# Two picked features gathered in the first step, six tables used whole, and six picks of the next step placed ahead of the second products

## The diff under test

The first step gathers two of the ten picked features (19 gathers a tile for 17) and picks eight; of the later steps only step 4 gathers one more than 17, where steps 3, 4 and 5 did. The number of gathers stays 278 and that of picks 77. Six tables are used whole in the first step, not seven; the tables go to other staging places, so that the first eight need no wait, and the tables of the two gathered features are loaded last. Six picks of step 1 stand ahead of tile 1's products, not four. SyncE loads the bottom rows of the first weights (`load_w1_bottom`) after it has read tile 0's scratch, where it did so right behind the tables, and the last of the three chunks of pair weights after it has written tile 1's scratch, where all three followed tile 0's reads.

```diff
--- before.py
+++ after.py
@@ -40,22 +40,30 @@
 PARTS = [(0, 112), (112, PICK_PART)]
 PICKED = [f for f in range(FEATURES) if ROWS[f] == PICK_ROWS][:NP]
-GATHERED_TOO = range(3, 6)
-GATHERED = [f for f in range(FEATURES) if f not in PICKED] + PICKED[:1]
-SLOTS = GATHERED + PICKED[1:]
+TOO = 2
+GATHERED_TOO = range(4, 5)
+GATHERED = [f for f in range(FEATURES) if f not in PICKED] + PICKED[:TOO]
+SLOTS = GATHERED + PICKED[TOO:]
 NG = len(GATHERED)
+def gathered_too(s):
+    return TOO if s == 0 else 1 if s in GATHERED_TOO else 0
 def gathers(tile):
-    return NG if tile // TILES in GATHERED_TOO else NG - 1
+    return NG - TOO + gathered_too(tile // TILES)
 def picks_of(s):
-    return range(1 if s in GATHERED_TOO else 0, NP)
-AHEAD = 4
+    return [*range(TOO, NP), *range(TOO)] if s == 1 else [*range(gathered_too(s), NP)]
+def ahead(s):
+    return 6 if s == 1 else 4
 def slot(tile):
@@ -69,21 +77,23 @@
 PASSES = [(0, 0), (1, 0), (0, 1)]
 STAGES = 8
-STAGE = [3, 4, 5, 6, 0, 1, 0, 2, 7, 0]
-WHOLE = [0, 1, 2, 3, 5, 7, 8]
-SPLIT_ORDER = [0, 1, 4, 6, 9, 5, 7, 2, 3, 8]
+STAGE = [3, 4, 3, 4, 5, 6, 0, 7, 1, 2]
+LOAD_ORDER = [*range(TOO, NP), *range(TOO)]
+WHOLE = [2, 3, 4, 5, 7, 9]
+SPLIT_ORDER = [2, 3, 6, 8, 9, 4, 0, 1, 5, 7]
 SPLITS = {n: place + 1 for place, n in enumerate(SPLIT_ORDER)}
-FIRST_HIGH = 0
-HIGHS_BEHIND = [[1], [2], [4], [3], [6], [5], [9], [7], [8], []]
-HIGHS = {n: place + 1 for place, n in enumerate([FIRST_HIGH] + sum(HIGHS_BEHIND, []))}
+FIRST_HIGH = 2
+HIGHS_BEHIND = {2: [3], 3: [4], 4: [6], 5: [5], 6: [8], 7: [9], 8: [0], 9: [1, 7]}
+HIGHS = {n: place + 1 for place, n in enumerate([FIRST_HIGH] + sum(HIGHS_BEHIND.values(), []))}
 WARM_UP = 24
 PIDS_RING = 4
-FIRST_PIDS = range(PIDS_RING, NP)
+FIRST_PICKS = NP - TOO
+FIRST_PIDS = range(PIDS_RING, FIRST_PICKS)
 ONEHOT_RING = 13
 QUADS = 4
@@ -148,13 +158,16 @@
     t = TILES * s
-    p, q = picks(s), picks(s + 1)[:AHEAD]
+    p, q = picks(s), picks(s + 1)[:ahead(s + 1)]
     a, b = turns(t), turns(t + 1)
     if s == 0:
-        return (p[:4] + a[:2] + p[4:6] + a[2:3] + p[6:8] + a[3:4] + p[8:9] + a[4:] + p[9:] + b[:1] + prods_of(t)
-                + q[:1] + b[1:2] + q[1:2] + b[2:3] + q[2:3] + b[3:4] + b[4:] + q[3:] + prods_of(t + 1))
-    p, l1, l2 = p[AHEAD:], h1(s - 1), h2(s - 2)
-    first = p[:3] + a[:2] + p[3:-1] + a[2:4] + l2[:1] + a[4:] + p[-1:] + l2[1:]
+        return (p[:4] + a[:2] + p[4:5] + a[2:3] + p[5:6] + a[3:4] + p[6:7] + a[4:] + p[7:] + b[:1] + prods_of(t)
+                + q[:1] + b[1:2] + q[1:2] + b[2:3] + q[2:4] + b[3:4] + q[4:5] + b[4:] + q[5:] + prods_of(t + 1))
+    p, l1, l2 = p[ahead(s):], h1(s - 1), h2(s - 2)
+    if s == 1:
+        first = p[:2] + a[:2] + p[2:] + a[2:]
+    else:
+        first = p[:3] + a[:2] + p[3:-1] + a[2:4] + l2[:1] + a[4:] + p[-1:] + l2[1:]
     first += prods_of(t)[:2] + y(s - 2) + prods_of(t)[2:]
     if s < STEPS - 1:
         return (first + q[:1] + l1[:1] + q[1:2] + b[:2] + l1[1:2] + q[2:3] + l1[2:3] + b[2:4] + l1[3:] + b[4:]
@@ -216,7 +229,7 @@
         hid2 = sb("hid2", [128, NC2, UNIT], fp32)
         weighted = hid2[:, 0, :]
         y_sb = hid2[0:1, 1, :]
-        first_pids = [(x1[:, n, :] if n < KC1 else hid2[:, n - KC1, :]).bitcast(i32) for n in range(len(FIRST_PIDS))]
+        first_pids = [x1[:, n, :].bitcast(i32) for n in range(len(FIRST_PIDS))]
         ones = sb("ones", [128, 128], fp32)
         ident = sb("ident", [128, 128], fp32)
         row_id_i = sb("row_id_i", [128, PICK_CHUNKS], i32)
@@ -283,7 +296,7 @@
         y_stored = sem("y_stored")
         def wait_table(queue, n):
-            loads = sum(STAGE[m] == STAGE[n] for m in range(n + 1))
+            loads = sum(STAGE[m] == STAGE[n] for m in LOAD_ORDER[:LOAD_ORDER.index(n) + 1])
             queue.wait_ge(table_loaded[STAGE[n]], 16 * len(PARTS) * loads)
         def wait_splits(queue, stages):
@@ -369,17 +382,21 @@
                                  ).then_inc(table_loaded[STAGE[n]], 16)
             sp.dma_start(gids[:, 0, :], gather_ids[:, 0, :]).then_inc(gids_loaded, 16)
-            for n in range(NP):
-                here_before = [SPLITS[m] for m in range(n) if STAGE[m] == STAGE[n]]
-                if here_before:
-                    sp.wait_ge(low_ready, max(here_before))
+            for place, n in enumerate(LOAD_ORDER):
+                for m in LOAD_ORDER[:place]:
+                    if STAGE[m] == STAGE[n]:
+                        sp.wait_ge(low_ready, SPLITS[m])
+                        if m in WHOLE:
+                            sp.wait_ge(shared_full, PLACE["pick", 0, m] + 1)
                 load_table(n)
-                if n == 1:
+                if place == 1:
                     sp.dma_start(gids[:, 1:, :], gather_ids[:, 1:, :]).then_inc(later_gids_loaded, 16)
-            wait_splits(sp, in_hid1)
-            sp.dma_start(w1_staged[0], w_bottom[0, :, :]).then_inc(w1_loaded[0], 16)
-            sp.dma_start(w1_staged[1], w_bottom[1, :, :]).then_inc(w1_loaded[1], 16)
+            def load_w1_bottom():
+                wait_splits(sp, in_hid1)
+                sp.dma_start(w1_staged[0], w_bottom[0, :, :]).then_inc(w1_loaded[0], 16)
+                sp.dma_start(w1_staged[1], w_bottom[1, :, :]).then_inc(w1_loaded[1], 16)
             def load_w1_pairs(c):
@@ -410,14 +427,17 @@
                             sp.wait_ge(x1_split, unit)
                         else:
-                            sp.wait_ge(onehot_ready, NP * PICK_CHUNKS)
+                            sp.wait_ge(onehot_ready, FIRST_PICKS * PICK_CHUNKS)
                         sp.dma_start(x1[:, 0, :], bottom_t[unit, :, :]).then_inc(bottom_loaded, 16)
+                    if tile == 1:
+                        load_w1_pairs(2)
                     wait_written(sp, tile)
                     if unit < LAST_UNIT:
                         for c in range(CHUNKS):
                             read_scratch(sp, tile, c, pairs_loaded)
                         if tile == 0:
-                            for c in range(CHUNKS):
+                            load_w1_bottom()
+                            for c in range(2):
                                 load_w1_pairs(c)
                     else:
                         for c in range(CHUNKS):
@@ -455,14 +475,14 @@
                     act.wait_ge(weights_loaded, 16 * WEIGHT_LOADS)
                     act.wait_ge(w1_split, KC1)
                 if what == "pick":
-                    if (s, n) == PICKS[NP]:
+                    if (s, n) == PICKS[FIRST_PICKS]:
                         wait_splits(act, in_features)
                     second = slot(TILES * s + 1)
-                    dst = features[:, 0:second + 1:second, :, NG - 1 + n, :]
+                    dst = features[:, 0:second + 1:second, :, NG - TOO + n, :]
                     nc.scalar.copy(dst, bank[:, 0:STEP].rearrange("d (g t m) -> d t m g", g=QUADS, t=TILES)
                                    ).then_inc(shared_free, 1)
-                    if NP <= PICK_PLACE[s, n] + PIDS_RING < len(PICKS):
+                    if FIRST_PICKS <= PICK_PLACE[s, n] + PIDS_RING < len(PICKS):
                         load_pids(PICK_PLACE[s, n] + PIDS_RING)
                 elif what == "h1":
                     nc.scalar.activation(hid1[:, n, :], bank[:, 0:UNIT], ACT.Relu,
@@ -525,12 +545,12 @@
                             wait_written(act, ALL_TILES - 1)
                             read_scratch(act, ALL_TILES - 1, 2, last_pairs_loaded[UNIT_TILES - 1][2])
                         if item[:2] == ("pick", 0):
-                            for g in [FIRST_PIDS[:3], FIRST_PIDS[3:]][item[2]] if item[2] < 2 else []:
-                                load_pids(g)
+                            if item[2] == TOO:
+                                for g in FIRST_PIDS:
+                                    load_pids(g)
                             for n in HIGHS_BEHIND[item[2]]:
                                 high_half(n)
-                        if item == ("pick", 1, 1):
+                        if item == ("pick", 1, NP - 1):
                             load_weights()
         @block.vector
@@ -623,32 +643,32 @@
                     for n in picks_of(s)[first:last]:
                         make_onehots(s, n)
-            make_onehots(0, 0)
-            make_onehots(0, 1)
-            low_half(0)
             make_onehots(0, 2)
-            low_half(1)
             make_onehots(0, 3)
-            for n in range(4, NP):
+            low_half(2)
+            make_onehots(0, 4)
+            low_half(3)
+            for n in range(5, NP):
                 if n not in WHOLE:
                     low_half(n)
                 make_onehots(0, n)
-            for n in SPLIT_ORDER[5:]:
+            for n in (9, 4, 0, 1):
                 low_half(n)
-            make_step_onehots(1, 0, 1)
-            split_w1([0])
-            make_step_onehots(1, 1, AHEAD)
-            split_w1([1])
-            make_step_onehots(1, AHEAD, AHEAD + 1)
-            split_w1([2])
```

(17 more changed lines are left out.)

## What the kernel has to compute

```python
e = jnp.stack([tbl_f[ids[:, f]] for f in range(27)], axis=1)      # tables of 1000, 1250, 12500 or 125000 rows
interactions = jnp.einsum('bfd,bgd->bfg', e, e).reshape(B, 27 * 27)
z = jnp.concatenate([r_bottom_mlp_out, interactions[:, TRIL_IDX]], axis=1)
h = jnp.concatenate([z, r_bottom_mlp_out], axis=1)                # 128 + 351 + 128 columns
h = jnp.maximum(h @ W_top1 + b_top1, 0.0)                         # 607 x 512
h = jnp.maximum(h @ W_top2 + b_top2, 0.0)                         # 512 x 256
y = h @ W_top3                                                    # 256 x 1
```

## Baseline

| | |
|---|---|
| time, median of 3 runs | 389.74 us (389.26 to 391.26) |
| profiled execution: time, span | 390.32 us, 388.5 us |
| TensorE busy | 375.3 us (97%), 3088 matmuls |
| VectorE busy | 234.2 us (60%) |
| ScalarE busy | 158.6 us (41%) |
| GpSimd busy | 271.2 us (70%) |
| gathers on GpSimd | 278, 267.9 us, and 81.7 us of issue between them |
| matmuls of picks from halves, TensorE | 1120, 148.5 us |
| transposes of gathered rows, TensorE | 278, 38.8 us |
| granted TensorE clock | 1.00 in every stretch |

### Its profile

One profiled execution on the slowest core, in us unless ns is written; L12 is line 12 of the kernel. 1 busy time (PEld: TensorE's weight loads), 2 busy tenths in 40 slices (PEclk: granted clock), 3 DMA queues, 4 the chain that ended last, 5 costly groups with the idle time before them and its releaser, 6 DMA issues.

```text
span 388.5 us, 8107 instructions
## 1 busy us (share of the span) xinstructions
PE 375.3 (97%) x3088; PEld 362.0 (93%) x3088; DVE 234.2 (60%) x720; ACT 158.6 (41%) x289; POOL 271.2 (70%) x289
## 2 busy tenths in 40 slices
PE   6799999899999999999999999999999999999987
PEld 6698999789999999999999999999999999999876
DVE  2599993996449754657446773757447763760120
ACT  2244534134443343344444334434443434435522
POOL 6777777777777777777777777777777777774020
PEclk9999999999999999999999999999999999999999
DMA  6987368553527245443526353453537254431220
GB/s 169 276 231 200 84 173 217 152 108 81 143 72 164 78 129 101 108 124 68 154 69 155 74 145 89 122 107 96 126 76 165 70 136 93 121 74 49 57 57 3
DMA packets 50234, 45.80 MB, mean 118 GB/s; under 512 B 30635, under 2 KB 42176, under 8 KB 50196
## 3 DMA queue, kind: packets, MB, share of 16 engines
q0 software_dynamic: 9024, 18.48, 19.7%
q1 hardware_dynamic: 28630, 16.12, 15.7%
q10 hardware_dynamic: 12542, 10.69, 11.9%
HBM read 39.27 MB, written 5.98 MB: 116 GB/s over the span
## 4 chain that ended last, share of the span: by engine, by line
PE 84%; DMA 8%; DVE 4%; SPq 1%; issue 1%; ACT 1%; DVEq 0%
PE shared L683 31%; PE prods L771 24%; PE shared L695 10%; PE shared L717 7%; PE turned L755 7%; DVE onehot L617 3%; DMA pids<-in_pick_ids 2%; PE shared L679 2%; DMA features<-in_tbl 2%; PE prods L695 2%; DMA hid<-in_w_pairs 1%; DMA products<-in_tbl 1%; DMA scratch<-products 1%; PE shared L744 1%; SPq L324 1%
## 5 line engine op out<-in xcount | busy, mean ns | idle before, releaser
L350 POOL DMA_INDIRECT rows<-in_tbl,gids x278 | 267.9, 963 | 85.8 <-issue 81.7
L617 DVE TENSOR_SCALAR onehot<-pids,row_id 125x256 fp32r<-125x256 int32 x568 | 177.4, 386 | 89.9 <-PE shared L683 78.4
L683 PE MATMUL shared<-onehot,halves 125*128 125x256 f32 x1120 | 148.5, 287 | 2.8 <-DVE onehot L617 2.8
L683 PEld LDWEIGHTS shared<-onehot,halves 125*128 125x128 f32 x1120 | 138.5, 191 | 5.3 <-ACT features L462 3.2
L771 PEld LDWEIGHTS prods<-features 128*108 128x108 f32 x1024 | 100.1, 175 | 2.4 <-issue 1.0
L771 PE MATMUL prods<-features 128*108 128x108 f32 x1024 | 101.0, 258 | 1.0 <-issue 0.5
L495 ACT COPY products<-prods 108x864 f32<-108x864 f32 x64 | 56.3, 880 | 51.2 <-PE prods L771 51.2
L462 ACT COPY features<-shared 128x256 f32<-128x256 f32 x77 | 28.7, 373 | 110.9 <-PE shared L683 96.0
L695 PE MATMUL shared<-x_half,w_half 128*128 128x256 f32 (+1 forms) x336 | 45.9, 286 | 0.0
L695 PEld LDWEIGHTS shared<-x_half,w_half 128*128 128x128 f32 (+1 forms) x336 | 42.1, 191 | 0.0
L484 ACT COPY features<-turned 128x512 f32<-128x512 f32 (+2 forms) x80 | 39.4, 532 | 3.5 <-issue 2.0
(11 more groups left out here) (44 smaller groups left out, 126.5 us busy)
## 6 DMA issues: line engine op xcount, KB each, us to landing
pids<-in_pick_ids ACTq DMA_DIRECT2D x71, 128.0 KB
scratch<-products SPq DMA_DIRECT2D x62, 91.1 KB
rows<-in_tbl,gids POOLq DMA_INDIRECT x278
x<-scratch SPq DMA_DIRECT2D x46, 52.0 KB
products<-in_tbl SPq DMA_DIRECT2D x5, 448.0 KB
features<-in_tbl SPq DMA_DIRECT2D x3, 448.0 KB
x<-in_bottom_t SPq DMA_DIRECT2D x8, 128.0 KB, 3.5
x<-scratch SPq DMA_DIRECT2D x46, 6.5 KB
```

What stands on the lines that cost most here:

```text
L350: pool.indirect_dma_start(rows[:, q % ROW_SLOTS, j * DIM:(j + 1) * DIM], None, tables[f][:, :], bass.IndirectOffsetOnAxis(ap=gids[:, s, t ...
L617: nc.vector.tensor_scalar(onehot[0:PICK_PART, w % ONEHOT_RING, :], ids[0:PICK_PART, :], row_id[0:PICK_PART, c:c + 1], None, ALU.is_equal). ...
L683: last = nc.tensor.matmul(dst, halves[0:PICK_PART, n, c, half, :], onehot[0:PICK_PART, (g * PICK_CHUNKS + c) % ONEHOT_RING, :], start=(hal ...
```

## Timing with the edit

Change in run time: +2.9%.

The changed kernel takes 400.97 us (median of 4 runs, 400.28 to 403.13) against 389.91 us for the kernel before beside it: a ratio of 1.0288 with a 95% interval of 1.0241 to 1.0336, slower by 11.1 us. The profiled execution has a span of 399.1 us, 10.6 more.

What follows compares the result with a forecast made beforehand. TensorE was taken to bound the kernel, full from 120 to 330 us, with VectorE and weight loads setting the pace before; 3.1 us lost up to tile 2's products plus 3.7 made about 6.8, say 6.5: 396.2 us, range 392.3 to 399.8.

Steps and rivals of the forecast that it cites:

- Tile 0's products 4 to 5 us earlier: Step 0: one whole pick (3.7 us) and one halves pick (2.2) less, a few transposes more; start near 40.5, not 44.8.
- The bottom weights hold tile 1's products to near 67 us: Step 1: load queues behind tile 0's scratch, lands near 62; split 2 us, one-hots 2.6; products near 67, not 61.4.
- The third chunk waits for tile 1's products and writes: Before tile 2's products: last pair weights wait for tile 1's products and their writes, about 6.3 + 0.9 + 3 us.
- Its transfer takes 4 to 5 us: Load of the last pair weights, after tile 1's writes: 4 to 5 us, entered in the sum as 4.5.
- From the chunk's landing to tile 2's products 7.8 us: Last pair weights split in 1.2 us, two more picks' one-hots 5.1, a few transposes 1.5, before tile 2's products.
- Two picks in steps 3 and 5 cost 3.7 us: Two halves picks given back on a full TensorE: 4.3 us less 0.6 of transposes, 3.7 us lost.
- The sum: Tile 2's products at 89.5 us against 86.4, 3.1 lost; with the 3.7 of two picks about 6.8, say 6.5.
- The other side: Weight transfers land within 2 us, VectorE loses its idle 5.8, tile 2's products 5 us sooner, near 387.5; faster 0.09.

## Review

### Why the prediction was right in direction and too small

**Main cause.** The change put two weight loads behind the scratch transfers, and VectorE, which makes one-hots and weight splits in one fixed order, could not make the next one-hots before they landed. The kernel went from 389.91 to 400.97 us. With the load of the third chunk of pair weights alone put back it took 393.56, with the load of the bottom rows alone 397.40, with both 390.16, the time of before: the third chunk is worth 7.4 us, the bottom rows 3.6, and together they are the loss. What else the change costs and wins (two picks in later steps, an earlier end of the first) about cancels. The prediction of 396.2 us, range 392.3 to 399.8, named this chain, and the time fell beyond its range: two terms failed, the transfer of the third chunk (4.5 us forecast, 7.6 measured) and TensorE's lower clock behind its waits (nothing forecast; some 2.7 us, an estimate from the matmul rows below).

**Tile 0's products 4 to 5 us earlier.** They start at 38.49 us for 44.83, 6.3 earlier. This is one execution: in the other six profiled kernels with the same first step they start 3.0 to 6.4 us earlier, and the forecast lies among these.

**The bottom weights hold tile 1's products to near 67 us.** The mechanism held. They were issued at 55.0, where 56.5 to 57 was forecast, and landed 3.8 us after the issue of the second half, for 5.3: at 59.2, for a forecast of 62. VectorE had waited 3.3 us, TensorE 4.7, and tile 1's products started at 65.14, 1.9 us before the forecast, although the pick ahead of them took 1.0 us longer at the lower clock.

**The third chunk waits for tile 1's products and writes.** This held as well: 10.2 us were forecast from products to issue, 10.6 were measured (65.14 to 75.72).

**Its transfer takes 4 to 5 us.** This is the term that was mis-sized most: it took 7.6 us. Already the pair weights of the kernel before had taken 5.3. The change also moved the load of the second layer's weights from step 1's second pick to behind its eighth, and ScalarE issued those 512 KB at 76.1 us, 0.4 after the chunk; in the kernel before they were issued at 56.6, 4.5 us ahead of the first pair chunk. The prediction never placed that load. With it issued at 67.5 us the chunk was used 5.2 us after its issue. With it beside the chunk four kernels show 6.2 to 7.6, so it is worth 1.0 to 2.4 us; why these four differ was not found. The Trainium skill, DMA: Bandwidth & Descriptors, section "Issuing engines are not separate DMA queues", says that transfers begun by different engines run on the same 16 DMA engines and interleave. The traces agree: 6.2 to 7.6 us beside the 512 KB of ScalarE's queue, 5.2 without.

**From the chunk's landing to tile 2's products 7.8 us** (1.2 for the split, 5.1 for one-hots, 1.5 for turns). It took 9.7 us (83.30 to 93.01). The one-hots took 4.92 us as forecast, but the two picks that use them took 6.23 and ended 1.8 us after the last one-hot, at a granted clock of 0.50 from 85 to 87 us; some 1.3 us of this is the clock (an estimate: 6.23 less the 4.9 of the one-hots). The prediction priced waits by their length alone. When TensorE transposed the identity in its waits, the pick behind the first wait took 2.74 us for 3.75 at a clock of 1.00, the products behind it 6.30 for 6.68, and the kernel 398.23 us, 2.7 less. The Trainium skill, TensorE: Matmul & The Clock Gate, section "HAM oscillation — how this bites in real kernels", tells of the array falling back to half clock while it waits for DMA; the trace agrees, with 0.50 behind waits of 4.7 and 8.4 us, here for one-hots that a DMA held up.

**Two picks in steps 3 and 5 cost 3.7 us.** It was 3.4: between the products of tiles 2 and 15 lie 276.58 us before, 279.98 after, and 276.61 when steps 3 and 5 gathered again.

**The sum.** Forecast were 3.1 us up to tile 2's products and 3.7 behind, 6.8, told as 6.5. The span shows 6.6, 3.4 and 0.6 at the end, 10.6. The first term is 3.5 us short: the transfer 3.1, the stretch from its landing to tile 2's products 1.9 (with 1.3 of lower clock), the stretch from tile 1's products to the issue 0.4, less 1.9 for tile 1's products at 65.1 and not 67. The lower clock is in three of these, by estimate 1.0 us ahead of tile 1's products (3.75 less 2.74), 0.4 in them (6.68 less 6.30) and 1.3 behind the second wait, 2.7 in all. With the waits filled the kernel won the first two, 0.4 of the third, and 0.6 us of a shorter transfer.

**The other side.** The strongest way to a gain was that the weight transfers land within 2 us, tile 2's products start 5 us sooner and the time ends near 387.5. By the prediction's own terms, 5 us won and 3.7 lost, that sum is 388.4. The transfers took 3.8 and 7.6 us. With both loads put back the kernel still came only to 390.16, where the kernel before took 389.59 beside it. The 3.4 us of the two picks remained, and TensorE now waited 2.5 us for gathered rows ahead of tile 2's products and ran them at a clock of 0.57. Those gathers come in a row at one in 1.25 us, with four more than before in step 0, and the one waited for started 6.3 us later than its counterpart before; that the four are the cause was not run by itself.

### What to carry to other kernels

When a load is moved, follow it from its new place in its queue to the first instruction that needs it, and then through everything that stands behind that instruction in the same engine's order: here two loads of weights not needed until much later held the one-hots that TensorE needed next. Look for every load that a reordering moves, also on other queues, since one beside it stretches the transfer. Price a long wait of TensorE with the work behind it at half clock as well: here that came to some 2.7 us behind two waits, by estimate.

### What the runs showed of the hardware

A wait of 4.7 us left the granted clock at 0.50 for the pick behind it (3.75 us), while 20 transposes in that wait, with 2.5 us of idle time left, kept it at 1.00 (2.74 us). But a shorter wait did not always leave the clock alone. With the bottom weights put back, a wait of 1.5 us ahead of the same pick was followed by 0.50 (3.51 us); with both loads put back the same wait of 1.5 us was followed by 1.00 (2.45 us).

The last 36 matmuls of the first layer took 4.6 or 6.1 us, behind short waits of 1.2 and up to 0.7 us in both cases; where they took 6.05 us, with the third chunk put back, the clock was 0.76 from 378 to 385 us. Nothing in the change touches them. The mean granted clock differs between executions of one kernel too (0.987 to 1.000 with both loads put back). Why the clock fell in some and not in others was not found.

A load of 234 KB was used 6.2 to 7.6 us after its issue where one of 512 KB from another queue was issued 0.4 us behind it, in four kernels, and 5.2 us after it in the one kernel where it was not.
